# Cross-attention and a mixture of experts on one core: the output and expert weights loaded one unit earlier

## The diff under test

The two loads and their two waits move by one pass of SP's loop, from `u = 15` to `u = 14`, and inside the pass they stand behind `turn_sums` and ahead of `spread_sums`. Nothing else is changed; in every other pass the order of SP's instructions stays as it was.

```diff
                 if u % 2 and (u + 3) // 2 < GROUPS:
                     load_qk((u + 3) // 2)
                     load_v((u + 3) // 2)
-                if w == UNITS:
+                if u > 0:
+                    turn_sums(u - 1)
+                if w == LAST:
+
                     sp.wait_ge(q_done, UNITS)
                     sp.wait_ge(k_done, HALVES * UNITS)
                     sp.dma_start(wo_sb[:, :, :], Wo_v).then_inc(tail_loaded, 16)
                     sp.dma_start(W_nat[:, :, :], W_v).then_inc(W_loaded, 16)
-                if u > 0:
-                    turn_sums(u - 1)
                 if u > 0:
                     spread_sums(u - 1)
```

## The program it belongs to

```python
q = (lat @ Wq)                      # 16 heads of 64
k, v = split(ctx @ Wkv)             # k is rotated: x1*cos - x2*sin, x2*cos + x1*sin
attn = softmax(clip(q @ k.T / 8, -11, 11))
x = x + (attn @ v) @ Wo + bo
# then: softmax gate over 8 experts, the best one, at most 128 tokens each,
# x = x + gate * (xn @ W[e].T + b[e])
```

## Where the time went without the edit

| | us |
|---|---|
| median of 3 runs (508.77 to 510.24) | 509.85 |
| the profiled execution, its own time | 510.5 |
| its span, from the first to the last instruction | 508.5 |
| PE busy in the span | 464.0 |
| DVE busy | 413.1 |
| ACT busy | 233.9 |
| POOL busy | 147.8 |

### Its profile

How to read it: one execution, slowest core, us unless ns; L and a number is a source line. 1 busy time by engine, 2 the same in 40 slices (tenths; PEclk the granted TensorE clock), 3 DMA queues, 4 the chain that set the end, 5 groups by cost and what they waited for, 6 DMA issues and landing times.

```text
span 508.5 us, 7077 instructions
## 1 busy us (share of the span) xinstructions
PE 464.0 (91%) x2540; PEld 290.0 (57%) x2540; DVE 413.1 (81%) x678; ACT 233.9 (46%) x320; POOL 147.8 (29%) x174
## 2 busy tenths in 40 slices
PE   0268889999999999999999999999999399999997
PEld 0257545655565555556555555556554255988875
DVE  5998999789879888977989798898979425678876
ACT  1556635555465555646464564546445111622000
POOL 4758750523223151322315052232505000000000
PEclk9878899999999999999999999999999699999999
DMA  8804032413422440342243144322314800000011
GB/s 196 250 21 43 1 33 72 44 30 40 98 42 25 102 43 25 39 105 42 24 104 37 27 43 103 44 24 43 31 33 42 266 3 22 23 0 1 2 41 41
DMA packets 36273, 28.00 MB, mean 55 GB/s; under 512 B 16744, under 2 KB 30064, under 8 KB 36240
## 3 DMA queue, kind: packets, MB, share of 16 engines
q0 software_dynamic: 6320, 8.53, 16.2%
q1 hardware_dynamic: 29920, 19.03, 12.8%
HBM read 17.98 MB, written 1.11 MB: 38 GB/s over the span
## 4 chain that ended last, share of the span: by engine, by line
PE 83%; DVE 9%; DMA 3%; issue 2%; ACT 2%; SPq 0%; DVEq 0%
PE psum L982 22%; PE psum L969 18%; PE psum L953 9%; PE psum L930 9%; PE psum L1109 9%; PE psum L913 4%; PE psum L1018 3%; PE psum L991 3%; PE psum L1025 2%; DVE probs L587 2%; DMA wo_sb<-in_L_xattn_Wo_dram 2%; DMA attn_T<-in_ctx_dram 1%; DVE probs L683 1%; DVE psum_acc L691 1%; DVE rs_b L570 1%
## 5 line engine op out<-in xcount | busy, mean ns | idle before, releaser
L349 POOL DMA_DIRECT2D k_rot<-k_sin x128 | 112.8, 1351 | 231.2 <-DVE k_rot L652 231.2
L466 ACT ACTIVATE probs<-psum 128x1024 f32<-128x1024 f32 x128 | 127.7, 1027 | 94.0 <-PE psum L969 93.3
L683 DVE TENSOR_SCALAR probs<-probs 128x1024 f32<-128x1024 f32 x128 | 88.3, 695 | 56.0 <-ACT probs L466 55.9
L982 PE MATMUL psum<-probs,v_sb 128*64 128x512 f32 x512 | 124.0, 605 | 0.0
L691 DVE TENSOR_TENSOR psum_acc<-psum_acc,probs 128x1024 f32<-128x1024 f32 x96 | 117.7, 1226 | 3.3
L982 PEld LDWEIGHTS psum<-probs,v_sb 128*64 128x64 f32 x512 | 31.1, 136 | 52.9 <-issue 39.9
L969 PE MATMUL psum<-q_hi,k_hi 64*128 64x512 f32 x256 | 58.0, 449 | 0.8 <-ACT probs L466 0.8
L969 PEld LDWEIGHTS psum<-q_hi,k_hi 64*128 64x128 f32 x256 | 24.2, 186 | 55.1 <-issue 49.0
L969 PE MATMUL psum<-q_lo,k_hi 64*128 64x512 f32 x256 | 50.8, 392 | 0.0
L969 PE MATMUL psum<-q_hi,k_lo 64*128 64x512 f32 x256 | 50.7, 391 | 0.0
L953 PE MATMUL psum<-wv_h,ctxT_h 128*128 128x256 f32 x128 | 39.8, 311 | 0.0
(11 more groups left out here) (139 smaller groups left out, 705.0 us busy)
## 6 DMA issues: line engine op xcount, KB each, us to landing
k_rot<-k_sin POOLq DMA_DIRECT2D x128, 64.0 KB, 3.1
rden_b<-rden_scratch SPq DMA_DIRECT2D x32, 128.0 KB, 2.9
attn_T<-in_ctx_dram SPq DMA_DIRECT2D x4, 512.0 KB, 6.8
wqk_raw<-in_L_xattn_Wq_dram SPq DMA_DIRECT2D x8, 256.0 KB, 3.2
wqk_raw<-in_L_xattn_Wkv_dram SPq DMA_DIRECT2D x8, 256.0 KB, 3.5
wv_raw<-in_L_xattn_Wkv_dram SPq DMA_DIRECT2D x8, 256.0 KB, 3.6
W_nat<-in_L_ffn_W_dram SPq DMA_DIRECT2D x1, 2048.0 KB, 12.7
x_sb<-in_x_dram SPq DMA_DIRECT2D x2, 512.0 KB, 4.6
```

The source lines that it names most:

```text
L349: pool.dma_start(k_rot[to, half, :], k_sin[of, half, :], accum_op=ALU.add).then_inc(k_swapped[half], 16)
L466: nc.scalar.activation(probs[:, c % P_SLOTS, :, :], scores[c % 2], ACT.Exp, scale=SCALE).then_inc(exp_done, 1)
L683: nc.vector.tensor_scalar(chunk(c), chunk(c), E_MIN, E_MAX, ALU.max, ALU.min).then_inc(clipped, 1)
L982: last = nc.tensor.matmul(o_ps[head_rows(h), :], v_sb[:, u // 2 % 2, j, at + h * DHEAD:at + (h + 1) * DHEAD], probs[:, c % P_SLOTS, h, :], ...
```

## On the chip

Change in run time: -1.7%.

The changed kernel takes 500.84 us (median of 4 runs, 500.00 to 501.30), the kernel before 509.44 us in the same study: a ratio of 0.9834, 95% interval 0.9814 to 0.9854, or 8.6 us (7.4 to 9.5) less. The forecast was 499.1 us, in a range of 498.0 to 502.6: the direction and the range hold, but a gain of 10.8 us lies outside the interval. The profiled execution took 500.61 us with a span of 498.6, against 510.5 and 508.5. Behind the loads, which are now L302 and L303, every line stands one lower in the changed file, so L1018 is now L1019. The runs gained 8.6 us and the two profiled executions 9.9 (510.5 - 500.6); how these go with 10.8 is the question of the experiments.

A forecast was written before the change was run, and what follows sets the result against it. PE was taken to set the pace, idle while waiting for `wo_sb`. Removing about 8.2 us of waiting and 2.57 us of slow clock gives 10.8 us: 509.85 - 10.8 = 499.1 us, range 498.0 to 502.6.

The forecast's parts named there:

- What bounds the kernel: PE sets the pace; its gap before the last unit's first output projection, 8.25 us waiting for `wo_sb`, is recoverable time.
- The issue and the landing of the weights: SP issues `wo_sb` at about 384.4, 10.5 us earlier; it lands at 392.1, 2.3 us before PE wants it.
- The sum: At the first output projection, about 8.2 us of idle time and 2.57 us of slow clock go: 10.8 us.
- a late swap: Swap of the last half of the keys late by up to the bound, time to 502.6 us; chance 0.18.
- The swap: The second half's key swap, sharing DMA engines with 3 MB of loads, lands 2.7 us later, costed at nothing.
- a cover of 3.5 us: The first `wo_whole` runs before PE needs `copy_o(14)`, so the swap may land 3.5 us later for nothing.
- The first rival: Swap leaves the loads too late for `high_k` of the last half: up to 502.4 us (0.18), 505.0 with clock (0.06).
- Its upper bound: Swap waits until all loads are through, landing at 400.2: 6.7 us later, 3.3 us beyond the cover, 502.4 us.
- the estimate from it: If each swap descriptor waits one 0.8 us turn, the swap lands 6.4 us late, 2.9 us are lost: 502.0 us.
- The spread of the sums: Unit 13's sums queue behind `W_nat`; `norm_heads(13)` runs at 403.6 to 405.0 instead of 399.27, costed at nothing.
- that rival: Spread 3 us beyond 408.0, past slack of 405.5 plus 1.3 us: 1.2 us at the normalised rows' transposes, 500.3; chance 0.07.
- The clock: PE's clock falls to 0.50 in the wait, making the first `wo_whole` 6.22 us instead of 3.65: 2.57 us.

## Afterwards

### Why the prediction was right or wrong

*What bounds the kernel: right.* PE sets the pace, and the gap of the earlier trace rows was what could be had.

*The issue and the landing of the weights: right.* SP issues `wo_sb` directly behind the sums, and L1019 has no wait for it in any of three profiles.

*The sum: its largest term was mis-sized.* The wait was put at 8.2 us and the clock at 2.57 us, from one execution. In three others the wait is 6.3, 7.2 and 6.4 us; the mean of wait and clock together is 9.6 us. Against the mean stretch before, 112.9 us, the changed kernel's mean of 103.7 is 9.2 us less, and the times say 8.6, 9.9 and 9.0 us in three comparisons. So about 1.2 of the 10.8 us are not in the mean of four executions. With PE's new gap taken off (0.07, 0.38 and 0.63, a mean of 0.4 us), 9.6 us come to 9.2. The forecast took the one landing that it had.

*That the range held is in part luck.* 500.84 us lies outside the 498.0 to 500.0 that the prediction held the most likely (0.62), in the part that it kept for a late swap (0.18). The late swap cost only 0.1 to 0.6 us. Most of the rest is the wait that was shorter in the other executions, for which no rival stood.

*The swap: right in the mechanism, and too small.* It was taken 2.7 us late and costed at nothing, in a cover of 3.5 us. It lands 3.4, 3.7 and 4.0 us late (start of `high_k` counted from the last scores: 2.5, 2.8 and 3.1 us after them, against 0.9 ahead of them before), and PE loses 0.1 to 0.6 us. The first rival came true to this small part: the sign that the prediction had set for it, more than 4.7 us of waiting on ACT and a wait of PE for `copy_o`, stands in two of the three profiles (4.68, 4.99 and 5.24 us). Its upper bound, by which the swap waits until the loads are through, is not what happened: in the first profile the swap's last packets move before 397.6, and `W_nat` lands at 398.4 (12.5 us after its issue). That the cover was named rightly, the kernels without it show.

The Trainium skill, "DMA: Bandwidth & Descriptors", section "Queues, rings and completion order", has a DMA engine take turns between its queues, packet by packet; the estimate from it was 6.4 us late. The trace agrees with the turns in part. In 389 to 393.4, with all four pieces issued or being issued, the queues of the changed kernel show no packet of the swap:

```profile
q1 hardware_dynamic: 1496, 1.52, 106.4%
```

and in 393.4 to 397.6 all of them, beside those of the loads:

```profile
q1 hardware_dynamic: 999, 0.95, 70.6%
q0 software_dynamic: 192, 0.26, 34.4%
```

So sharing it is, but only after a wait of some 3 us: the first packet starts 4.8 to 4.9 us after POOL's first issue in the three profiles (here 393.75, issued at 388.94), where it was 1.6 in the kernel before. What ends that wait is open. It is not the end of the loads, as with 2 MB more the first packet starts after 4.9 us. No run has this swap beside a smaller load.

*The spread of the sums: right that it costs nothing, for another reason in part.* `rden_b` is issued 4.0 us late (398.54, with 0.8 taken off 397.7, against 393.71), earlier than the prediction had the store landing (400.2 or 401.6). `norm_heads(13)` was expected to wait for it; what it waited behind was DVE's work that the late swap had held up. The price in that rival, beyond its slack, was too high: 2 MB more made `norm_heads(13)` wait for `rden_b`, and PE still lost nothing at the normalised rows.

*The clock: right,* 2.4 to 3.0 us in four profiles, and it came back as a price of its own where a gap of 4.05 us was made.

*That 0.3% tells two kernels apart* was too strict: the kernel before takes 507.5 to 512.1 us in 15 runs.

### What to carry to other kernels

A wait for a transfer in one profile is one draw. Before it is put into a sum as it stands, take a second profile; here the waits were 6.3 to 8.25 us in four. A load that is moved early is hidden, but what it meets on the way is not free: find the transfer that it will run beside, what stands behind that one, and which work of the pacing engine covers the delay. Here 3.65 us of matmuls covered all but 0.1 to 0.6 of a delay of 3.4 to 4.0 us, and the same kernel without that cover gave most of its gain back. Moving only the load that was waited for avoided the meeting altogether, at a time that the runs can't tell from the full change.

### What the runs showed of the hardware

Accumulating transfers issued by GpSimd moved no packet for some 3 us beside 3 MB of loads from SP's queue: the first started 4.8 to 4.9 us after the issue, against 1.6 without loads, and 4.9 us beside 5 MB. They then shared the engines with the loads (192 packets beside 999 in 4.2 us). SP itself can be held at an issue behind loads: directly behind 3 MB the first of two transfers that move 2 KB of sums each took it 5.12 us to issue, where it else took 1.11 for both, and with 5 MB issued the store of the sums took 5.77 us, where it is else 0.34. And a gap of PE of 4.05 us, in which the clock fell to 0.50, cost 3.0 us more in the matmuls behind it.
